# A two-layer graph network: node rows by accumulating DMAs, group 1's z3 in its own buffers and banks, another order of node products

### What does this kernel compute?

```python
# x: 1250 x 512, 20000 edges sorted by dst, edge_attr: 20000 x 64; mish(a) = a * tanh(softplus(a))
h = relu(layernorm(x))
e = concat([h[src], h[dst], edge_attr])
messages = mish(mish(e @ W1 + b1) @ W2 + b2)
agg = segment_sum(messages, dst)
u = mish(concat([h, agg]) @ W3 + b3)
x = x + layernorm(h + u @ W4 + b4) * gamma0 + beta0
h = relu(layernorm(x))
mean = segment_sum(h[src], dst) / max(degree, 1)
x = x + layernorm(h @ Ws + mean @ Wn + bias) * gamma1 + beta1
```

### Which lines change?

The rows of `h` plus `b4`, of `x` plus `beta0` and of `x1` plus `beta1` were made by a plain load and a GpSimd addition. Now a load brings the vector (or the `x1` rows), and a DMA issued by GpSimd adds the other operand in place. `ht` has four buffers, so the `h` rows of two groups are in flight. Group 1 has its own `g_hi`, `g_lo` and PSUM banks 4 and 5 for z3. TensorE's order of node products is written out: `z3` of group 1 follows the last sums, and `z3` of groups 2 to 4 and `W4` of group 1 stand earlier. `Wn` is loaded and split before `Ws`, and the high parts of both are copied by ScalarE. The node rows' additions for `y` of groups 0 and 1 (`y_high`, `y_low`) stand earlier in their groups.

```diff
-W_ORDER = ["W1a", "W3a", "W1b", "W2", "W3b", "W4", "Ws", "Wn"]
+Z3_BANK = [0, 4, 0, 0, 0]
+W_ORDER = ["W1a", "W3a", "W1b", "W2", "W3b", "W4", "Wn", "Ws"]
 # sync
-            def rows_in(g):
-                for j in range(2):
-                    n = 2 * g + j
-                    sp.dma_start(xt[j][:], x[n * P:(n + 1) * P, :]).then_inc(s_ht2[j], 16)
-                    sp.dma_start(ht[j][:], tab_h[n * P:(n + 1) * P, :]).then_inc(s_ht2[j], 16)
+            def h_rows_in(g):
+                for j in range(2):
+                    k = (2 * g + j) % 4
+                    sp.dma_start(ht[k][:], v["b4"].partition_broadcast(P)).then_inc(s_b4in[g % 2], 16)
+            def x_rows_in(g):
+                for j in range(2):
+                    sp.dma_start(xt[j][:], v["beta0"].partition_broadcast(P)).then_inc(s_betain, 16)
...
             for g in range(NG):
                 x1_out(g)
                 if g + 1 < NG:
-                    rows_in(g + 1)
+                    x_rows_in(g + 1)
+                if g + 2 < NG:
+                    h_rows_in(g + 2)
 # gpsimd
-            def rows(g):
-                for j in range(2):
-                    pool.wait_ge(s_ht2[j], 32 * g + 32)
-                    pool.tensor_tensor(ht[j][:], ht[j][:], vec["b4"][:], ALU.add).then_inc(s_hb, 1)
-                    pool.tensor_tensor(xt[j][:], xt[j][:], vec["beta0"][:], ALU.add).then_inc(s_xb, 1)
+            def h_rows(g):
+                for j in range(2):
+                    n = 2 * g + j
+                    k = n % 4
+                    pool.wait_ge(s_b4in[g % 2], 32 * (g // 2) + 32)
+                    pool.dma_start(ht[k][:], tab_h[n * P:(n + 1) * P, :], accum_op=ALU.add).then_inc(s_hrow[g % 2], 16)
+            def x_rows(g):
+                for j in range(2):
+                    n = 2 * g + j
+                    pool.wait_ge(s_betain, 32 * g + 32)
+                    pool.dma_start(xt[j][:], x[n * P:(n + 1) * P, :], accum_op=ALU.add).then_inc(s_xrow[j], 16)
...
-                pool.tensor_tensor(x1t[k][:], x1t[k][:], vec["beta1"][:], ALU.add).then_inc(s_xb4, 1)
+                pool.dma_start(x1t[k][:], v["beta1"].partition_broadcast(P), accum_op=ALU.add).then_inc(s_bx1[k], 16)
 # scalar, after the last messages
+            for k in (6, 7):
...
+                act.activation(w_hi[W_SLOT[W_ORDER[k]]][:], w_raw[W_RAW[k]][:], ACT.Copy).then_inc(s_whi, 1)
 # vector, end of the edges
                     hots(mm, 4)
-                    add(mm, 3)
-                    dve.wait_ge(s_msg, 2 * PAIRS - 2)
-                    z3_in(0)
-                    dve.wait_ge(s_agg, PAIRS - 1)
+                    dve.wait_ge(s_pre2, 2 * PAIRS)
                     agg_high(1)
                     agg_low(1)
-                    dve.wait_ge(s_pre2, 2 * PAIRS)
-                    split_w(6)
+                    tail2(mm, 4)
+                    dve.wait_ge(s_msg, 2 * PAIRS)
+                    z3_add(0)
+                    add(mm, 3)
+                    z3_cap(0)
                     low_w(6)
-                    tail2(mm, 4)
-                    split_w(7)
-                    u_out(0)
-                    u_low(0)
-                    low_w(7)
                     add(mm, 4)
...
+                    agg_high(2)
+                    agg_low(2)
+                    u_out(0)
+                    u_low(0)
+                    z3_in(1)
+                    low_w(7)
 # vector, nodes2: z3_in(g + 1) and agg(g + 2) change places and are left out for g = 0;
 # y_low(g - 1) moves ahead of the x1 rows for g = 1 and 2
 # tensor
                     z3_product(0)
                     add_up(mm, 1)
-                    nodes2_all(lambda: add_up(mm, 2))
+                    add_up(mm, 2)
+                    z3_product(1)
...
-                def nodes2(g, ahead, behind):
-                    if ahead:
-                        z3_product(g + 1)
-                    if behind:
-                        h2_turned(g - 1)
-                    else:
-                        last_sums()
-                    ... W4 of g, then y_product(g - 1), q_product(g - 1)
+            def nodes2_all():
+                w4_product(0)
+                z3_product(2)
+                w4_product(1)
+                h2_turned(0)
+                z3_product(3)
+                y_product(0)
+                q_product(0)
+                w4_product(2)
+                h2_turned(1)
+                z3_product(4)
+                y_product(1)
+                q_product(1)
+                for g in range(3, NG):
+                    h2_turned(g - 1)
+                    w4_product(g)
+                    y_product(g - 1)
+                    q_product(g - 1)
```

More of the change, by code:

```diff
@@ L192, in build @@
         g_hi = sb("g_hi", [P, C, GW], F32R)
-        r3 = sb("r3", [P, 2, D])
+        u_lo = sb("u_lo", [P, C, GW], F32R)
         z3 = sb("z3", [P, 2, D])
@@ L201, in build @@
         u_at = top[0]
-        u_lo = sb("u_lo", [P, C, GW], F32R)
+        r3 = sb("r3", [P, 2, D])
         u_hi = sb("u_hi", [P, C, GW], F32R)
         xt = [sb(f"xt{j}", [P, D]) for j in range(2)]
-        ht = [sb(f"ht{j}", [P, D]) for j in range(2)]
-        vec.update({k: sb(f"vec_{k}", [P, D]) for k in ("b4", "beta0", "gamma0")})
+        ht = [sb(f"ht{j}", [P, D]) for j in range(4)]
+        vec["gamma0"] = sb("vec_gamma0", [P, D])
+        g_hi = [g_hi, nc.alloc_sbuf_tensor_at("g_hi1", [P, C, GW], F32R, offset=w3a_lo_at)]
+        g_lo = [g_lo, nc.alloc_sbuf_tensor_at("g_lo1", [P, C, GW], F32R, offset=w3a_lo_at + C * GW * 4)]
         h2o = [nc.alloc_sbuf_tensor_at(f"h2o{j}", [P, D], F32, offset=w1c_at + j * D * 4) for j in range(2)]
@@ L216, in build @@
         adj_f = [sb(f"adj_f{b}", [P, NP], F32R) for b in range(2)]
-        vec.update({k: sb(f"vec_{k}", [P, D]) for k in ("gamma1", "beta1")})
+        vec.update({k: sb(f"vec_{k}", [P, D]) for k in ("gamma1",)})
         assert top[0] <= adj_at
@@ L243, in build @@
         s_ident = sem("ident_in")
-        s_idh = sem("half_ident_in")
         s_idrows = sem("ident_rows_stored")
@@ L259, in build @@
         s_ea = [sem(f"edge_attr_in{q}") for q in range(2)]
-        s_ht2 = [sem(f"node_rows_in{j}") for j in range(2)]
+        s_b4in = [sem(f"b4_in_h_rows{k}") for k in range(2)]
+        s_betain = sem("beta0_in_x_rows")
+        s_hrow = [sem(f"h_rows_added{k}") for k in range(2)]
+        s_xrow = [sem(f"x_rows_added{j}") for j in range(2)]
+        s_bx1 = [sem(f"beta1_added{k}") for k in range(4)]
         s_x1st = [sem(f"x1_stored{k}") for k in range(4)]
@@ L327, in build @@
         s_o4 = sem("out4_in_psum")
-        s_hb = sem("h_plus_b4")
         s_y = sem("y_ready")
@@ L334, in build @@
         s_t2 = sem("ln2_steps")
-        s_xb = sem("x_plus_beta")
         s_x1r = sem("x1_ready")
@@ L352, in build @@
         s_h4 = sem("h4_ready")
-        s_xb4 = sem("x1_plus_beta")
         s_bn4 = sem("ln4_stats")
@@ L415, in _ @@
             sp.dma_start(ident[:], ident_d).then_inc(s_ident, 16)
-            sp.dma_start(id_h[:], ident_h).then_inc(s_idh, 16)
+            sp.dma_start(id_h[:], ident_h).then_inc(s_ident, 16)
             for h in range(2):
@@ L470, in _ @@
             tables_out(1, 2)
-            sp.wait_ge(s_idh, 16)
+            sp.wait_ge(s_ident, 32)
             for n in range(NT):
@@ L492, in _ @@
             load_w(7)
-            for j in range(2):
-                sp.wait_ge(s_tabh[j], 16 * NG)
             sp.wait_ge(s_pre1, PAIRS)
-            def rows_in(g):
+            def h_rows_in(g):
                 for j in range(2):
-                    n = 2 * g + j
-                    sp.dma_start(xt[j][:], x[n * P:(n + 1) * P, :]).then_inc(s_ht2[j], 16)
-                    sp.dma_start(ht[j][:], tab_h[n * P:(n + 1) * P, :]).then_inc(s_ht2[j], 16)
+                    k = (2 * g + j) % 4
[3 more added lines that the diff above has]
+                    sp.dma_start(xt[j][:], v["beta0"].partition_broadcast(P)).then_inc(s_betain, 16)
             def x1_out(g):
@@ L511, in adj_rows @@
                 sp.dma_start(adj_in[i % 2][:], adj_d[FIN[i]]).then_inc(s_adjin[i % 2], 16)
-            rows_in(0)
-            for k in ("b4", "beta0", "gamma0"):
-                sp.dma_start(vec[k][:], v[k].partition_broadcast(P)).then_inc(s_vec, 16)
+            h_rows_in(0)
+            x_rows_in(0)
+            sp.dma_start(vec["gamma0"][:], v["gamma0"].partition_broadcast(P)).then_inc(s_vec, 16)
+            h_rows_in(1)
             sp.wait_ge(s_adj_done, 1)
@@ L531, in _ @@
             sp.wait_ge(s_o4, NT)
-            for k in ("gamma1", "beta1"):
-                sp.dma_start(vec[k][:], v[k].partition_broadcast(P)).then_inc(s_vec4, 16)
+            sp.dma_start(vec["gamma1"][:], v["gamma1"].partition_broadcast(P)).then_inc(s_vec4, 16)
             for k in range(4):
@@ L646, in _ @@
             step((PAIRS - 3) // 4, 2)
-            def rows(g):
+            def h_rows(g):
                 for j in range(2):
```

(116 more changed lines are left out.)

### What did one profiled run look like?

How to read it: one execution, slowest core, us unless ns; L and a number is a source line. 1 busy time by engine, 2 the same in 40 slices (tenths; PEclk the granted TensorE clock), 3 DMA queues, 4 the chain that set the end, 5 groups by cost and what they waited for, 6 DMA issues and landing times. The chain is left out here.

```text
span 1065.8 us, 19159 instructions
## 1 busy us (share of the span) xinstructions
PE 1026.7 (96%) x6042; PEld 897.3 (84%) x6042; DVE 908.0 (85%) x1650; ACT 736.7 (69%) x818; POOL 529.5 (50%) x396
## 2 busy tenths in 40 slices
PE   6999899999999999999999999999999987999997
PEld 5779688888888888888888888888888786887785
DVE  6634999999999999999999999999999978776365
ACT  1313688888888888888888888888888744443221
POOL 0305766666666666666666666666665301211110
PEclk9999999999999999999999999999999968999999
DMA  8775566666666666666666566666667542111043
GB/s 282 173 247 116 129 134 138 135 136 134 129 132 128 137 132 130 133 130 130 140 129 129 129 131 137 131 130 135 129 130 197 136 93 94 60 60 60 13 141 106
DMA packets 83567, 138.92 MB, mean 130 GB/s; under 512 B 25090, under 2 KB 36050, under 8 KB 83538
## 3 DMA queue, kind: packets, MB, share of 16 engines
q0 software_dynamic: 35392, 88.04, 40.6%
q1 hardware_dynamic: 48146, 50.51, 16.2%
HBM read 122.84 MB, written 15.66 MB: 130 GB/s over the span
## 5 line engine op out<-in xcount | busy, mean ns | idle before, releaser
L593 POOL DMA_INDIRECT ga<-tab_b,idx_ab x158 | 264.1, 1671 | 168.6 <-DMA ga<-tab_a,idx_ab 139.5
L582 POOL DMA_INDIRECT ga<-tab_a,idx_ab x158 | 201.9, 1278 | 112.7 <-PE psum L1539 62.5
L1556 PE MATMUL psum<-w_hi,h_hi 128*128 128x512 f32 x632 | 254.3, 402 | 1.4 <-DVE h_hi L1023 1.3
L1556 PE MATMUL psum<-w_lo,h_hi 128*128 128x512 f32 x632 | 247.6, 392 | 0.0
L1577 PEld LDWEIGHTS psum<-onehot,r 128*128 128x128 f32 x1264 | 154.8, 193 | 6.1
L1561 PE MATMUL psum<-w_hi,h_lo 128*128 128x512 f32 x632 | 157.4, 391 | 1.8 <-DVE h_lo L1030 1.8
L1577 PE MATMUL psum<-onehot,r 128*128 128x48 f32 x1264 | 150.0, 272 | 0.0
L721 ACT ACTIVATE r<-psum 128x1024 f32<-128x1024 f32 x79 | 81.3, 1029 | 96.4 <-PE psum L1539 96.4
L1561 PEld LDWEIGHTS psum<-w_hi,h_lo 128*128 128x128 f32 x632 | 118.7, 188 | 27.7 <-DVE h_lo L1030 2.9
L1556 PEld LDWEIGHTS psum<-w_hi,h_hi 128*128 128x128 f32 x632 | 118.8, 188 | 25.1 <-DVE h_hi L1023 1.7
L1556 PEld LDWEIGHTS psum<-w_lo,h_hi 128*128 128x128 f32 x632 | 118.9, 188 | 23.5
(11 more groups left out here) (140 smaller groups left out, 2026.2 us busy)
## 6 DMA issues: line engine op xcount, KB each, us to landing
ea_raw<-ea_t SPq DMA_DIRECT2D x158, 64.0 KB
adj_d<-adjT SPq DMA_DIRECT2D x10, 320.0 KB, 5.3
adj_in<-adj_d SPq DMA_DIRECT2D x10, 320.0 KB, 3.5
xin<-x SPq DMA_DIRECT2D x10, 256.0 KB, 4.0
tab_h<-hout SPq DMA_DIRECT2D x10, 256.0 KB, 4.9
tab_a<-a_sb SPq DMA_DIRECT2D x10, 256.0 KB, 5.4
tab_b<-b_sb SPq DMA_DIRECT2D x10, 256.0 KB, 4.3
xt<-x SPq DMA_DIRECT2D x10, 256.0 KB, 3.0
```

Source lines behind the costliest of these rows:

```text
L582: pool.indirect_dma_start(out=ga[q][:, j, :], out_offset=None, in_=tab_a, in_offset=bass.IndirectOffsetOnAxis(ap=idx_ab[c // 2 % 2][:, q, ...
L593: pool.indirect_dma_start(out=ga[q][:, j, 0:D], out_offset=None, in_=tab_b, in_offset=bass.IndirectOffsetOnAxis(ap=idx_ab[c // 2 % 2][:, q ...
L1556: pe.matmul(o, h1_hi[q][:, k, j * P:(j + 1) * P], part[slot][:, k, :], start=k + i == 0, stop=False)
```

### How fast was the old version?

| what | value |
|---|---|
| median of three runs | 1068.15 us (1067.25 to 1069.19) |
| the profiled execution | 1067.6 us, span 1065.8 us, mean granted clock 0.985 |
| TensorE matmul busy | 1026.7 us (96%) |
| VectorE busy | 908.0 us (85%) |
| ScalarE busy | 736.7 us (69%) |
| GpSimd busy | 529.5 us (50%) |

### What did the forecast say?

The prediction took TensorE, waiting or at its lower clock, to set the kernel's end. Savings of 1.8 + 5 + 1.5 + 4 + 1.7 = 14 us off 1068 gave 1054 us, 8 times in 10 between 1046 and 1063.

### What happened to the run time?

The kernel now needs 1.3% less time.

The changed kernel takes 1053.47 us (median of four runs, 1052.33 to 1054.19), the kernel before 1067.7 us beside it. The ratio is 0.9871, with a 95% interval of 0.9853 to 0.9888, which is 13.8 us of 1067.7, clear of the noise (the two medians differ by 14.2 us). The profiled span is 1051.3 us and the mean granted clock 0.994.

A forecast was written before the change was run, and what follows sets the result against it.

The forecast's parts named there:

- The first step: Last edge pair: GpSimd's additions stretch h_lo; removing them saves 1.8 us of wait and some 5 us of clock.
- The second step: z3 of group 1: own buffers bring its split early against the 4.3 us g_lo wait; credit 1 to 2 us.
- The third step: Turning group 0's h2: products put ahead shorten the 6.3 us layer-norm wait to about 2 us; credit 4 us.
- The 1.7 us of clock around it: Around group 0's layer-norm wait: a shorter stall may save 1 to 2 us of lowered clock, summed as 1.7.
- The later groups: Node stage's later groups and the adjacency stage: claimed to keep their order and length.
- the sum: End of the kernel: predicted savings 1.8 + 5 + 1.5 + 4 + 1.7 = 14 us off 1068.
- The rows by DMA: Node rows: one group of slack, about 20 us, against a load and an accumulation.

### Why the prediction came out near, and where its steps were off

The main cause of the 13.8 us: TensorE had its next products ready where it used to wait. The whole change but for the row DMAs (the order of products, group 1's own z3 buffers and the splits), with the rows still made by GpSimd's additions, gave a ratio of 0.9899 (10.8 us), and putting W4 of group 1 back behind the turning of group 0's h2 cost the changed kernel a wait of 5.4 us with a lowered clock behind it. The row DMAs alone gave 0.9942 (6.2 us). Together they give 13.8 us, not 17.0; the intervals would still allow a plain sum, and it is the traces that show the overlap. The order of Wn and Ws, ScalarE's copies of their high parts and the earlier splits of y were not tried alone, so their part of the 10.8 us is not shown.

- The first step held that GpSimd's additions of node rows stretch h_lo, that TensorE waits 1.8 us and then loses some 5 us of clock. Both sizes were right. In the kernel before, the windows from 852 to 864 us lost 5.1 us, counted as TensorE's busy time in each window times what the granted clock lacks to 1.00. The first two and the last of the six (length, busy us of PE, PEld, DVE, ACT, POOL, granted clock, DMA share, GB/s):

```profile
852.00:854.00 2.00, 1.82 (x6) 1.45 (x7) 2.00 (x3) 0.15 (x1) 2.00 (x2) 0.82 0.97 216
854.00:856.00 2.00, 2.00 (x9) 1.79 (x8) 1.97 (x4) 1.97 (x2) 0.96 (x1) 0.50 0.96 211
...
862.00:864.00 2.00, 2.00 (x13) 2.00 (x13) 0.00 (x0) 1.95 (x2) 0.00 (x0) 0.62 0.97 219
```

  Holding the additions back by a single wait, with no DMA changed, brought h_lo from 1.80 to 1.22 us and a ratio of 0.9957. Thus, as far as the intervals tell, the accumulating DMAs help by what GpSimd no longer does, not by rows that come sooner. The Trainium skill, SBUF — State Buffer, section "Who interferes with whom", states that a VectorE instruction with two SBUF inputs contends with a GpSimd instruction that reads SBUF, and one with at most one SBUF input outside the 2-port modes does not. The trace agrees: beside the additions h_lo from two SBUF tiles took 1.80 instead of 1.22 us, while the two h2s subtractions from PSUM beside later additions (904.80 us) took 1.28 us, as they do without them. Steps with one SBUF input stretched as well (r took 1.77 instead of 0.69 us); which mode they ran in, the trace does not show.
- The second step credited 1 to 2 us for z3 of group 1: with buffers of its own its split would come early, but the last sums would wait for messages and W4 of group 0 for u. The wait for g_lo (4.3 us, and 2.3 us of clock behind it) gave way to a wait of 1.3 us on the last sums with 3.4 us of clock behind it: 6.6 against 4.7 us, a credit of 1.9. That the size fits is partly luck: the waits alone give 3.0 us, and the step had neither the clock lost behind the old wait nor the clock lost behind the new one. Its reason was off as well: with z3 of group 1 in the shared buffers again, but still behind the last sums, no wait for g_lo came back, so the new order took it away and not the buffers. W4 of group 0 did not wait at all. The fall behind the last sums is also why the parts don't add up in the traces: with the additions in place the clock has fallen earlier, behind h_lo (3.4 us), and does not fall at the last sums, so taking the additions away from the new order saves the wait but only moves the fall.
- The third step credited 4 us for the wait of 6.3 us for group 0's norms, with z3 of group 2 and W4 of group 1 put ahead of it and some 2 us left. z3 of group 2 already stood there in the kernel before (from 888.32 us); only W4 of group 1 is new, and with it the wait is gone and not 2 us long. What is left stands elsewhere: 0.6 us for u_lo, 1.0 us for z, and 1.0 us for the norms of group 2, as z3 of group 4 no longer stands ahead of that group's turning. This makes 3.7 us, near the credit by other waits than the step had in mind. The 1.7 us of clock around it were 1.9 us (900 to 906 us in the kernel before).
- The later groups were said to keep their order and length. Neither held: z3 of groups 3 and 4 and W4 of group 2 moved, with the new wait of group 2 just told. And TensorE waits 2.2 us for y_lo in both kernels, but only in the kernel before the clock falls behind it, which cost 1.7 us there. This was not in the sum. The adjacency stage did keep its length: from TensorE's wait for h2s, the last of the node stage, to the end it is 76.5 us before and 76.6 us after.
- The rows by DMA were said to have slack. VectorE waits for no row in the changed kernel; the accumulating DMAs land 5.6 us after their issue (median).

Added up, waits fall from 16.2 to 7.2 us (9.0) and lowered clock from 11.0 to 3.4 us (7.6). This is 16.6 us against 15.6 us that the changed kernel's trace is shorter behind the last h_hi copy; the remaining 1.0 us was not traced to a place. Of the 15.6 us, 1.7 are the fall behind y_lo that the sum did not have; without it 13.9 us remain. So the sum of 14 us came near, but two of its terms, for z3 of group 1 and for group 0's norms, reached their size by other waits and falls of the clock than the prediction named.

### What carries over to other kernels?

When TensorE waits for a chain of small steps on other engines, look in the fixed order for a product whose operands are already there and put it into the gap; one swap was worth a wait of 5.4 us here. When a VectorE step takes longer than its twin in the same kernel (1.80 against 1.22 us), see what GpSimd does in those microseconds before anything else, and try first to move that work: one wait gave 4.6 us where the accumulating DMAs gave 6.2 us, with overlapping intervals. And count a wait together with the clock behind it, since a removed fall may come back behind the next short wait.

### What did the runs show of the hardware?

The same wait can cost or not cost clock. In all seven traces TensorE waits 2.2 us for y_lo at the same place in the program. The clock fell behind it in three: in the kernel before, in the changed kernel with its rows made by GpSimd's additions, and in the changed kernel with W4 of group 1 put back behind the turning of group 0's h2. In the other four it stayed at 1.00. The kernel before, then the one with the additions held back, in windows:

```profile
966.00:968.00 2.00, 0.00 (x0) 0.00 (x0) 1.31 (x3) 1.14 (x3) 1.44 (x2) 1.00 0.72 265
968.00:970.00 2.00, 1.88 (x11) 1.69 (x12) 1.70 (x3) 1.08 (x2) 2.00 (x2) 0.84 0.04 8
970.00:972.00 2.00, 2.00 (x6) 1.59 (x5) 0.76 (x2) 0.00 (x0) 1.53 (x2) 0.50 0.00 0
972.00:974.00 2.00, 2.00 (x8) 1.59 (x8) 0.44 (x1) 0.00 (x0) 0.00 (x0) 0.81 0.00 0
```

```profile
960.00:965.00 5.00, 2.78 (x17) 2.14 (x16) 3.10 (x6) 3.20 (x6) 3.49 (x3) 1.00 0.51 174
965.00:970.00 5.00, 5.00 (x24) 4.13 (x23) 2.62 (x6) 0.41 (x2) 1.52 (x2) 1.00 0.00 0
```

The loss is 2 x (0.16 + 0.50 + 0.19) = 1.7 us in the first and none in the second, with the same order of node products and the same wait. On the other side, the 1.3 us wait of the changed kernel's last sums was followed by 3.4 us of loss. So the length of a wait alone did not tell here whether the clock fell; a difference of 1.7 us between two single traces of this kernel may be this and nothing else.
